# The light network's bias matmul with 128 rows, and the convolution's first tap on ScalarE

## What was changed

The constants of the bias matmul get all 128 rows, with zeros in the new rows of `b2`. The first tap with the bias is computed by ScalarE behind `pad`, under a semaphore of its own (`h_tap`), and VectorE begins with the second tap. The counts of `h_conv` go by three taps in place of four.

```diff
-                    ... blank=([LO + 1, C], F32), ones=([LO + 1, P], F32R), b2=([LO + 1, C], F32R), minus=([P, P], F32R))
+                    ... blank=([P, C], F32), ones=([P, P], F32R), b2=([P, C], F32R), minus=([P, P], F32R))
...
             def pad(b):
-                act.wait_ge(s.h_conv, TAPS * KH * b)
+                act.wait_ge(s.h_conv, PAD * KH * b)
...
+            def first_tap(b, par):
+                if isinstance(b, int) and b == 0:
+                    act.wait_ge(s.h_pad, 1)
+                if not (isinstance(b, int) and b < 2):
+                    act.wait_ge(s.h_m1, KH * (b - 1))
+                for j in range(KH):
+                    act.wait_ge(s.h_xpad, KH * b + j + 1)
+                    nc.scalar.activation(w.xc[:, par, j, :], w.pad[:, j, 0:N], ACT.Identity, scale=g.conv_w[:, j, 0:1],
+                                         bias=g.conv_b[:, j:j + 1]).then_inc(s.h_tap, 1)
...
                 if first:
                     pad(i + 1)
+                    first_tap(i + 1, 1 - par)
                     gate(i + 1, 1 - par, (0,))
...
             def convolve(b, par, taps):
-                if 0 in taps and not (isinstance(b, int) and b < 2):
-                    v.wait_ge(s.h_m1, KH * (b - 1))
                 for k in taps:
                     for j in range(KH):
-                        if k == 0:
-                            v.wait_ge(s.h_xpad, KH * b + j + 1)
-                            ins = nc.vector.tensor_scalar(w.xc[:, par, j, :], w.pad[:, j, 0:N], g.conv_w[:, j, 0:1], g.conv_b[:, j:j + 1],
-                                                          ALU.mult, ALU.add)
+                        if k == 1:
+                            v.wait_ge(s.h_tap, KH * b + j + 1)
                         else:
-                            v.wait_ge(s.h_conv, TAPS * KH * b + (k - 1) * KH + j + 1)
-                            ins = nc.vector.scalar_tensor_tensor(...)
-                        ins.then_inc(s.h_conv, 1)
+                            v.wait_ge(s.h_conv, PAD * KH * b + (k - 2) * KH + j + 1)
+                        nc.vector.scalar_tensor_tensor(...).then_inc(s.h_conv, 1)
...
                 if first:
-                    convolve(i + 1, 1 - par, range(TAPS - 1))
+                    convolve(i + 1, 1 - par, range(1, TAPS - 1))
```

More of the change, by code:

```diff
@@ L143, in build @@
                                   "b_y b_yh b_yl b_gat b_ygh b_ygl b_tr b_ot b_h b_gf b_glo b_dn b_o b_oh b_ol b_sc b_x b_mom"),
-            h=semaphores(ctx, nc, "h_ln3 h_sd3 h_x0 h_xn h_tp h_xhi h_xlo h_xh h_xpad h_pad h_conv h_chi h_clo h_gate "
+            h=semaphores(ctx, nc, "h_ln3 h_sd3 h_x0 h_xn h_tp h_xhi h_xlo h_xh h_xpad h_pad h_tap h_conv h_chi h_clo h_gate "
                                   "h_gelu h_fg h_sig h_alpha h_sq h_beta h_m1 h_xi h_scan h_z h_zhi h_zlo h_out "
@@ L744, in light_phase @@
                     row=([B, N], F32), junk=([B, N], F32), kth=([B, N], F32), u=([B, 2], F32), u0=([B, 1], F32), parts=([B, PARTS], F32), lu=([B, PARTS], F32), log=([B, 1], F32),
-                    A=([B, 1], F32), top=([B, 1], F32), blank=([LO + 1, C], F32), ones=([LO + 1, P], F32R), b2=([LO + 1, C], F32R), minus=([P, P], F32R))
+                    A=([B, 1], F32), top=([B, 1], F32), blank=([P, C], F32), ones=([P, P], F32R), b2=([P, C], F32R), minus=([P, P], F32R))
         yt_h, yt_l = [part[:, :].rearrange("p (k n) -> p k n", k=KC) for part in (kept.rows_h, kept.rows_l)]
@@ L1711, in convolve @@
             def convolve(b, par, taps):
-                if 0 in taps and not (isinstance(b, int) and b < 2):
-                    v.wait_ge(s.h_m1, KH * (b - 1))
                 for k in taps:
                     for j in range(KH):
-                        if k == 0:
-                            v.wait_ge(s.h_xpad, KH * b + j + 1)
-                            ins = nc.vector.tensor_scalar(w.xc[:, par, j, :], w.pad[:, j, 0:N], g.conv_w[:, j, 0:1], g.conv_b[:, j:j + 1],
-                                                          ALU.mult, ALU.add)
-                        else:
-                            v.wait_ge(s.h_conv, TAPS * KH * b + (k - 1) * KH + j + 1)
-                            ins = nc.vector.scalar_tensor_tensor(w.xc[:, par, j, :], w.pad[:, j, k:k + N], g.conv_w[:, j, k:k + 1],
-                                                                 w.xc[:, par, j, :], ALU.mult, ALU.add)
-                        ins.then_inc(s.h_conv, 1)
+                        if k == 1:
+                            v.wait_ge(s.h_tap, KH * b + j + 1)
+                        else:
+                            v.wait_ge(s.h_conv, PAD * KH * b + (k - 2) * KH + j + 1)
+                        nc.vector.scalar_tensor_tensor(w.xc[:, par, j, :], w.pad[:, j, k:k + N], g.conv_w[:, j, k:k + 1],
+                                                       w.xc[:, par, j, :], ALU.mult, ALU.add).then_inc(s.h_conv, 1)
             def hi_c(b, par, mid):
@@ L1730, in hi_c @@
                     v.wait_ge(s.h_fg, 2 * KH * b)
-                v.wait_ge(s.h_conv, TAPS * KH * (b + 1))
+                v.wait_ge(s.h_conv, PAD * KH * (b + 1))
                 for j in range(KH):
```

## What the kernel has to compute

```python
def ffn(x, gamma, w1, b1, w2, b2):
    h = rms_norm(x, gamma)
    h = jax.nn.gelu(h @ w1 + b1, approximate=False)
    return h @ w2 + b2

def _hawk(x, input_w, conv_w, conv_b, gates_w, gates_b, forget_base, output_w):
    gi = jnp.einsum('ntc,hc->nth', x, input_w)
    gate, xh = jnp.split(gi, 2, axis=-1)                      # 384 channels each
    y = causal depthwise convolution of xh with conv_w, 4 taps
    xh = y + conv_b
    fg = jnp.einsum('nth,gh->ntg', xh, gates_w) + gates_b
    forget, inp = jnp.split(fg, 2, axis=-1)
    alpha = jnp.exp(-8.0 * jax.nn.softplus(forget_base) * jax.nn.sigmoid(forget))
    xi = jnp.sqrt(1.0 - alpha ** 2) * jax.nn.sigmoid(inp) * xh
    h = scan of h[t] = alpha[t] * h[t-1] + xi[t]
    return jnp.einsum('nth,dh->ntd', jax.nn.gelu(gate, approximate=False) * h, output_w)

x = x + _L0_attn_a_ref(_layernorm(x), ...)
x = x + _L0_ffn_ref(_layernorm(x), ...)      # light ffn (hidden 128) on all rows, heavy ffn (1024) on 256 routed rows
x = x + _L0_attn_b_ref(_layernorm(x), ...)   # _hawk
x = x + _L0_ffn_ref(_layernorm(x), ...)
```

## Baseline

| what | before |
|---|---|
| time, median of 3 | 936.14 us (934.78 to 937.92) |
| profiled execution, its own time | 937.76 us |
| its span | 936.0 us |
| busy: PE / DVE / ACT / POOL | 768.0 / 705.9 / 488.8 / 369.2 us |
| granted TensorE clock, mean | 0.914 |
| PE tenths, 702 to 772 us (second light stage) | 5, 8, 9 |
| DVE tenths, 702 to 772 us | 7, 7, 6 |
| DVE tenths, 491 to 655 us (recurrent stage) | 9, 9, 9, 9, 9, 9, 9 |

### One profiled run, no edit

The page is one execution under the profiler, slowest core; times in us unless marked ns, Lnnn a source line. Parts: engine busy times, 40 slices in busy tenths (PEclk is TensorE's granted clock), DMA queues, the critical chain, the costliest instruction groups (busy, mean ns, idle before and its releaser), DMA issues. The chain is left out here.

```text
span 936.0 us, 14265 instructions
## 1 busy us (share of the span) xinstructions
PE 768.0 (82%) x4632; PEld 668.5 (71%) x4632; DVE 705.9 (75%) x1604; ACT 488.8 (52%) x908; POOL 369.2 (39%) x242
## 2 busy tenths in 40 slices
PE   3889999558967999978987987898725894999996
PEld 3777788446657999976776866777624663999996
DVE  4689876786566778669589999999887768566753
ACT  4433343056564656543755765576615665465643
POOL 2743322076234353323154533643418633344330
PEclk9999999868879999998998998989976897999999
DMA  9101000000020000000000000000000002010011
GB/s 342 57 1 50 0 0 1 0 1 0 1 79 1 1 0 0 1 1 1 1 1 0 1 1 0 0 0 1 1 0 0 1 1 80 1 47 22 22 46 46
DMA packets 8639, 18.98 MB, mean 20 GB/s; under 512 B 769, under 2 KB 5377, under 8 KB 7953
## 3 DMA queue, kind: packets, MB, share of 16 engines
q1 hardware_dynamic: 8448, 18.39, 5.5%
q10 hardware_dynamic: 144, 0.02, 0.0%
HBM read 14.17 MB, written 4.23 MB: 20 GB/s over the span
## 5 line engine op out<-in xcount | busy, mean ns | idle before, releaser
L1276 ACT ACTIVATE h_gh<-h_hid,g_vec 128x256 fp32r<-128x256 f32 x128 | 60.9, 476 | 97.7 <-PE h_hid L83 97.7
L1339 DVE TENSOR_TENSOR h_gl<-h_hid,h_gh 128x512 fp32r<-128x512 f32 x64 | 43.8, 687 | 64.9 <-ACT h_hid L1277 63.8
L1849 POOL TENSOR_TENSOR h_si<-h_si,h_xc 128x512 f32<-128x512 f32 x21 | 42.2, 2035 | 113.9 <-ACT h_si L1634 113.9
L83 PE MATMUL h_ring<-h_xc_h,g_gw_h 128*128 128x512 f32 x144 | 62.9, 437 | 28.8 <-ACT k_keys L1663 25.1
L83 PE MATMUL h_yg<-g_w_h,h_gh 128*128 128x256 f32 x256 | 75.2, 294 | 7.3 <-DVE h_gl L1339 6.8
L969 DVE SCALAR_TENSOR_TENSOR l_junk<-l_exp,l_u,l_kth 8x512 f32<-8x512 f32 x100 | 73.8, 738 | 5.0 <-ACT l_exp L895 1.8
L83 PE MATMUL h_hid<-h_yg_h,g_w_h 128*128 128x256 f32 x256 | 71.4, 279 | 0.5 <-DVE h_yg_l L1331 0.5
L83 PE MATMUL h_yg<-g_w_l,h_gh 128*128 128x256 f32 x256 | 71.8, 280 | 0.0
L83 PE MATMUL h_yg<-g_w_h,h_gl 128*128 128x256 f32 x256 | 71.7, 280 | 0.0
L83 PE MATMUL h_hid<-h_yg_l,g_w_h 128*128 128x256 f32 x256 | 71.1, 278 | 0.0
L83 PE MATMUL h_hid<-h_yg_h,g_w_l 128*128 128x256 f32 x256 | 71.1, 278 | 0.0
(11 more groups left out here) (314 smaller groups left out, 2657.8 us busy)
## 6 DMA issues: line engine op xcount, KB each, us to landing
k_keys<-key_rows SPq DMA_DIRECT2D x14, 256.0 KB, 4.4
out<-g_x SPq DMA_DIRECT2D x7, 512.0 KB, 2.9
g_x<-in_x SPq DMA_DIRECT2D x2, 1536.0 KB, 12.6
raw_ff<-in_w SPq DMA_DIRECT2D x2, 1152.0 KB, 17.6
raw_ff<-in_gw SPq DMA_DIRECT2D x1, 1152.0 KB, 5.0
g_x<-in_x SPq DMA_DIRECT2D x2, 512.0 KB, 5.7
raw_qkv<-in_qkv SPq DMA_DIRECT2D x1, 768.0 KB, 6.0
raw_ff<-in_iw SPq DMA_DIRECT2D x1, 768.0 KB, 4.4
```

The source lines that it names most:

```text
L83: mm = nc.tensor.matmul(out, st, mv, start=first and n == 0, stop=last and n == len(flat) - 1, skip_group_check=True)
L1276: nc.scalar.activation(w.gh[:, p % 2, u % 2, :], whole, ACT.Gelu, bias=g.b1[:, u:u + 1])
L1339: nc.vector.tensor_tensor(w.gl[:, p % 2, :, :], hid[p % 2][:, :].rearrange("p (u s) -> p u s", u=2), w.gh[:, p % 2, :, :].bitcast(F32), AL ...
L1849: nc.gpsimd.tensor_tensor(w.si[:, j, :], w.si[:, j, :], w.xc[:, par, j, :], ALU.mult).then_inc(s.h_m1, 1)
```

## Timing with the edit

Change in run time: -2.5%.

The changed kernel took 911.87 us (median of 4 runs, 911.74 to 912.87), the kernel before beside it 935.46 us (934.67 to 937.92): a ratio of 0.9746 with a 95% interval of 0.9725 to 0.9766, 23.6 us less.

A forecast was written before the change was run, and what follows sets the result against it. VectorE was taken to bound the recurrent stage, and TensorE to share the light stages' pace with VectorE's routing recurrence and the evictions. The sum was 936 - 9 - 6 = 921 us, range 911 to 931.

The forecast's parts named there:

- VectorE sets the pace of the recurrent stage, and 9 of the tap's 11.6 us come off: Recurrent stage: VectorE at 9 tenths from 491 to 655 us; 24 first taps of 541 ns leave it, 9 us counted.
- About 2 us more per sequence lies in a hole of ScalarE: Recurrent stage: ScalarE's added tap work fits its 9.03 us wait for the gated product, after the table load.
- The wait of 8.8 us for GpSimd that was to be met earlier: Recurrent stage: the scans wait 8.8 us in all for GpSimd, which a faster VectorE would meet earlier.
- Both excesses of 0.1 us: Light network: bias matmul of 380 ns and the main one mostly following it, 384 ns, against 279 ns for main ones.
- 64 x 0.2 = 12.8 us of TensorE at most: Both light stages: 64 bias matmuls, each with 0.2 us of excess, give at most 12.8 us of TensorE.
- TensorE shares the pace of the light stages, so 6 us, about half, are counted: Light stages: TensorE at 5, 8 and 9 tenths shares the pace with VectorE's routing recurrence and evictions; 6 us counted.
- The way to a slower kernel: ScalarE loads another table twice per sequence, 2 x 1.28 us, and delays gate and sigmoids: about 944 us; slower, chance 0.04.
- Fills on GpSimd cost the same: Larger fills of the bias constants on GpSimd keep their free size, so no added cost.

## Looking back

### Why the prediction was right in its way and too small in its size

I forecast 921 us, between 911 and 931 us, as the sum of 9 us in the recurrent stage and 6 us in the light stages. The kernel took 911.87 us, only 0.9 us inside the low edge of the range. The main cause of the outcome is that the bias matmul no longer changes the number of rows: with the 128 rows alone the kernel took 921.0 us beside 936.7 us, 15.7 us less, two thirds of the whole gain. In the traces the six light stages with a 33-row matmul in every output tile took 71.4 to 74.6 us and the six with 128 rows 65.1 to 66.1 us. The rest is the tap that VectorE no longer computes, 9.7 us of the recurrent stage.

- *VectorE sets the pace of the recurrent stage, and 9 of the tap's 11.6 us come off.* Right. The stage is 261.9, 263.1 and 263.6 us in the three traces with the tap on ScalarE, and 272.1 to 273.7 us in the four without, means of 262.9 and 272.6 us: 9.7 us. When VectorE computed the tap once more where it had stood, while ScalarE still did it too, the stage went back to 274.6 us and the kernel to 923.1 us. So the stage's gain goes with VectorE's work, not with the tap's new place. In the whole time of the kernel with the tap alone only 5.6 us appeared (931.1 and 931.0 us beside 936.7 and 936.6 us). At equal granted clock it was 7.6 and 8.7 us, an estimate from a line through 30 runs of the kernel before; the rest is open. With the 128 rows in place the tap was worth 9.1 us (921.0 to 911.9 us, from two sets of runs).
- *About 2 us more per sequence lies in a hole of ScalarE.* Right: three taps took 2.22 us, and the wait behind the next table load was still 2.96 to 6.98 us in the five passes that have it. The wait of 8.8 us for GpSimd that was to be met earlier did not grow.
- *Both excesses of 0.1 us come from the array being emptied when the number of rows changes.* That they come from the change of rows is right; that the array is emptied then is not seen in a trace. With the four 33-row matmuls of a sequence behind one another, the rows change twice per sequence and not eight times, and the kernel took 921.8 us with all 33-row matmuls kept. The inner ones of the four then start 0.12 us apart, as matmuls of 128 rows do.
- *64 x 0.2 = 12.8 us of TensorE at most.* Here the prediction failed, in size. It summed what the durations exceed, 0.1 us for the bias matmul and 0.1 us for the next, and called the sum a bound. The distances from start to start show 0.39 us per tile: each group of four matmuls started 0.86 us after the last one and starts 0.47 us after it now. The bound was 25 us, and the measured light gain of 14.8 us lies above what I had called the most.
- *TensorE shares the pace of the light stages, so 6 us, about half, are counted.* The share came out near half (14.8 of 25 us), but nothing in the prediction fixed it, so that is luck; the base was too small by half. What caps the gain is the routing on VectorE and the logarithm and table load behind it: in the changed kernel TensorE waits 4.83 us for them at the end of the first light stage, and with the bias matmuls left out altogether the light stages took 64.9 and 64.4 us, against 66.0 and 66.1 us with 128 rows, only 2.8 us less for 7.5 us of TensorE.
- *The way to a slower kernel: another table load on ScalarE, twice per sequence.* It did not come. The first tap ran under the table that was there, between the copies and the load for the gate.
- *Fills on GpSimd cost the same.* Right: GpSimd had 40.6 us of work in the first light stage before and 41.0 us after.

The two parts stand beside one another: the ratios of the parts alone, 0.9821 and 0.9942, multiply to 0.9764, inside the interval of the whole (0.9725 to 0.9766).

### What to carry to other kernels

Read the cost of a matmul from the distances between starts, not from its duration: a matmul that looked 0.1 us too long took 0.39 us of its engine here, most of it in the starts of the two matmuls behind it. Where a matmul with few rows stands between others of 128 rows, pad its operands with zeros to 128 rows, or put all of its kind together; both gave about 15 us here. And an engine that waits for a tiny operation on another one, as VectorE did for a logarithm of 24 elements, may be waiting for what stands ahead of it in that other engine's order.

### What the runs showed of the hardware

- Each change between matmuls of 128 and of 33 rows (256 columns) cost TensorE 0.09 us at the change and 0.10 us one matmul later. Matmuls of 33 rows behind one another started 0.12 us apart, like those of 128 rows.
- The 33-row matmul had nearly the same weight load as the others, 183 ns at the median with 33 rows and 188 ns with 128, so its fewer rows saved almost nothing there. The Trainium skill, TensorE: Matmul & The Clock Gate, section LDWEIGHTS (loading the stationary operand), says that the columns decide and not the contraction size; the trace agrees.
- The tap with scale and bias took ScalarE 812 ns on 128x512 elements where a copy of that shape took 590 ns, and VectorE's form of it 541 ns. The move costs ScalarE one and a half times what it saves VectorE.
- The products of GpSimd on the same buffers went from a mean of 2035 to 1705 ns when the first tap left VectorE, and were back at 2003 ns when VectorE repeated it, while VectorE's normalisation went from 1385 to 1138 ns and back to 1392 ns. In the trace of the kernel before, the 51 of the 72 taps on VectorE beside which no GpSimd instruction of over 0.9 us ran took 755 ns at most, and the 21 beside one took 1567 ns in the mean, though three of these were not slowed. So the taps that were slow were all beside work of GpSimd; the reason was not tried.
